# Copying each head's key rows by DMA into cleared planes instead of masking them on GpSimd

**Profiler page.** The page is one execution under the profiler, slowest core; times in us unless marked ns, Lnnn a source line. Parts: engine busy times, 40 slices in busy tenths (PEclk is TensorE's granted clock), DMA queues, the critical chain, the costliest instruction groups (busy, mean ns, idle before and its releaser), DMA issues.

```text
span 1710.3 us, 31730 instructions
## 1 busy us (share of the span) xinstructions
PE 1523.0 (89%) x12113; PEld 761.4 (45%) x12240; DVE 919.2 (54%) x1868; ACT 780.5 (46%) x1743; POOL 430.5 (25%) x523
## 2 busy tenths in 40 slices
PE   6568888887888888886899999999999999999997
PEld 3334444343434443333344444444444444444443
DVE  2368888787878888676653333322333233333332
ACT  1448888787878887775621121112111121112110
POOL 1165555555555555332210000000000000000000
PEclk9889999999999999897999999999999999999999
DMA  9211111111111100205810000000000000000000
GB/s 350 83 53 39 51 51 51 51 51 51 51 51 51 50 26 27 87 26 186 282 51 25 1 25 25 25 7 18 25 25 25 0 25 25 25 0 25 25 13 13
DMA packets 30553, 88.32 MB, mean 52 GB/s; under 512 B 4592, under 2 KB 5360, under 8 KB 30448
## 3 DMA queue, kind: packets, MB, share of 16 engines
q1 hardware_dynamic: 22672, 65.12, 10.9%
q10 hardware_dynamic: 7776, 21.70, 3.3%
HBM read 67.93 MB, written 18.87 MB: 51 GB/s over the span
## 4 chain that ended last, share of the span: by engine, by line
PE 47%; issue 4%; DVE 1%; DMA 1%; ACT 1%; POOL 0%; POOLq 0%; ACTq 0%; DVEq 0%
PE yb L1284 22%; PE ub L1257 22%; PE tb L1269 2%; PE xbank L1232 1%; PE lb L1296 0%; DMA x_tiles<-in_up_w 0%; DMA inv_up_or_beta<-in_up_w 0%; DMA xT<-in_up_w 0%; DVE up_lo L1156 0%; DVE expert_lo L1156 0%; DVE xT L1143 0%; DVE st L1116 0%; DVE down_lo L1156 0%; ACT up_hi L1068 0%; DVE rw L1171 0%
## 5 line engine op out<-in xcount | busy, mean ns | idle before, releaser
L473 ACT ACTIVATE vbd<-tbank 32x128 f32<-32x128 f32 x1024 | 274.0, 268 | 63.0 <-PE tbank L778 40.1
L1257 PE MATMUL ub<-up_hi,xT 128*128 128x512 bf16 x1008 | 238.9, 380 | 4.3 <-issue 3.5
L1284 PE MATMUL yb<-down_hi,hT 128*128 128x512 bf16 x1006 | 236.6, 380 | 5.5 <-issue 4.7
L1149 DVE COPY hT<-tb 128x1024 bf16<-128x1024 bf16 x80 | 55.3, 691 | 288.5 <-PE tb L1269 288.5
L373 POOL TENSOR_SCALAR kz<-kp,headmask 128x528 f32<-128x528 f32 (+1 forms) x256 | 193.9, 777 | 0.0
L1088 ACT ACTIVATE rl<-ub 128x512 f32<-128x512 f32 x64 | 38.1, 596 | 301.5 <-PE ub L1257 301.5
L1049 POOL TENSOR_TENSOR st<-st,neg_half 128x1 f32<-128x1 f32 x16 | 23.4, 1460 | 586.9 <-DVE st L1121 586.9
L1083 ACT ACTIVATE hf<-ub,rw 128x512 f32<-128x512 f32 x16 | 11.0, 687 | 339.5 <-DVE rw L1171 339.5
L1257 PEld LDWEIGHTS ub<-up_hi,xT 128*128 128x128 bf16 x1024 | 98.8, 98 | 117.7 <-issue 4.6
L1284 PEld LDWEIGHTS yb<-down_hi,hT 128*128 128x128 bf16 x1024 | 98.1, 98 | 114.5 <-issue 5.3
L1257 PE MATMUL ub<-up_lo,xT 128*128 128x512 bf16 x512 | 122.2, 382 | 0.0
(11 more groups left out here) (206 smaller groups left out, 2516.2 us busy)
## 6 DMA issues: line engine op xcount, KB each, us to landing
x_tiles<-in_x SPq DMA_DIRECT2D x16, 512.0 KB, 4.4
ctxa<-in_ctx SPq DMA_DIRECT2D x16, 512.0 KB, 5.3
ctxc<-in_ctx SPq DMA_DIRECT2D x16, 512.0 KB, 3.5
x_scratch<-x3o ACTq DMA_DIRECT2D x16, 512.0 KB, 2.8
x_tiles<-x_scratch SPq DMA_DIRECT2D x16, 512.0 KB, 3.3
out<-x_tiles ACTq DMA_DIRECT2D x16, 512.0 KB, 2.7
fc<-in_fc_w SPq DMA_DIRECT2D x1, 2048.0 KB, 15.2
stage<-in_gate_t SPq DMA_DIRECT2D x1, 2048.0 KB, 24.0
```

The lines of the kernel that those rows point to most:

```text
L473: act.activation(vbd[j % 2][k][r, u, :, 0:HD], vwin[r, P * k:P * k + P].rearrange("p (h d) -> p h d", d=HD), ACT.Copy).then_inc(S["vbd_rea ...
L1149: dve.tensor_copy(hT[q][:].rearrange("p a k n -> p (a k n)"), tb[:, q, :]).then_inc(S["hT_copied"], 1)
L1257: ins = pe.matmul(ub[:, (ch + p) % 2, :], xT[p][xa][:, k, :], w[wa][:, k, c0:c0 + HALF], start=(q == 0 and k == 0), stop=(q == 2 and k == ...
L1284: ins = pe.matmul(yb[:, HALF * h:HALF * h + HALF], hT[(ch + p) % 2][:, xa, k, :], w[wa][:, k0 + k, HALF * h:HALF * h + HALF], start=(ch == ...
```

**Timings so far.**

| what | value |
|---|---|
| time, median of 3 runs | 1714.43 us (1714.02 to 1717.05) |
| span of the profiled execution | 1710.3 us |
| last issue of the first half's result store (L535) | 783.4 us |
| busy in all: PE, DVE, ACT, POOL | 1523.0, 919.2, 780.5, 430.5 us |
| busy from 400 to 500 us: PE, DVE, ACT, POOL | 82.09, 82.37, 82.89, 56.78 us |
| masks (L373): count, busy | 256, 193.9 us |
| granted TensorE clock, 400 to 500 us | 0.98 |
| DMA landing, median: x tile, first ctx load, second ctx load (512 KB each) | 4.4, 5.3, 3.5 us |

**Reference program.**

```python
x = x + tanh(g_xattn[0]) * L0_xattn(ctx, ctx, layernorm(x))
x = x + tanh(g_ffn[0])   * L0_ffn(layernorm(x))         # int8-style quantised SwiGLU
x = x + tanh(g_xattn[1]) * L1_xattn(layernorm(x), ctx)  # windowed attention
x = x + tanh(g_ffn[1])   * L1_ffn(layernorm(x))         # second half of the kernel

def L1_xattn(x, cond):          # per tile: x, cond are 128 x 1024
    q, k, v = Wq @ x + bq, Wk @ cond + bk, Wv @ cond + bv
    k, v = pad(k, 8, 7), pad(v, 8, 7)
    dots[h, t, w] = sum_d q[h, d, t] * k[h, d, t + w] * 16 ** -0.5   # w in 0..15
    out[h, d, t] = sum_w softmax(dots)[h, t, w] * v[h, d, t + w]
    return Wo @ out + bo
```

**Modification.** The masks on GpSimd go. GpSimd clears all of `kz` once in step 0 (`kz_clear`), and SyncE copies the 16 rows of each head from `kp` to its plane: 8 copies for `kz0` and 8 for `kz1` per tile, of 16 rows each, with the waits that the masks had on the readers of the previous planes. The copies count 16 each on the semaphores. The loads of x and of the first ctx move: step i issues those of step i+1, ahead of its other transfers.

```diff
@@ SyncE
+                def heads(lo, hi, name):
+                    for h in range(HEADS):
+                        r = slice(HD * h, HD * h + HD)
+                        sp.dma_start(kz[r, h, lo:hi], kp[r, lo:hi]).then_inc(S[name], 16)
+
+                def loads(a, p):
+                    if positive(a - 1):
+                        sp.wait_ge(S["x1_ready"], a - 1)
+                    sp.dma_start(xin[p][:], x[a]).then_inc(S[f"x_in{p}"], 16)
+                    if positive(a - 1):
+                        sp.wait_ge(S["context_done"], a - 1)
+                    sp.dma_start(ctxa[p][:], ctx_in[a]).then_inc(S[f"ctxa_in{p}"], 16)
+
                 def step(i, p, turn):
-                    if A and not (isinstance(i, int) and i == 0):
-                        if positive(a - 1):
-                            sp.wait_ge(S["x1_ready"], a - 1)
-                        sp.dma_start(xin[p][:], x[a]).then_inc(S[f"x_in{p}"], 16)
-                        if positive(a - 1):
-                            sp.wait_ge(S["context_done"], a - 1)
-                        sp.dma_start(ctxa[p][:], ctx_in[a]).then_inc(S[f"ctxa_in{p}"], 16)
+                    if live(a + 1, T):
+                        loads(a + 1, 1 - p)
                     if DD:
                         if positive(d):
                             sp.wait_ge(S["v_done"], d)
                         sp.dma_start(ctxc[:], ctx_in[d]).then_inc(S["ctxc_in"], 16)
+                        sp.wait_ge(S["k_copied"], d + 1)
+                        if isinstance(d, int) and d == 0:
+                            sp.wait_ge(S["kz_clear"], 1)
+                        if C:
+                            sp.wait_ge(S["s_done"], c * NB + 5)
+                        heads(0, KH, "kz0_ready")
+                        if C:
+                            sp.wait_ge(S["s_done"], c * NB + NB)
+                        heads(KH, UP, "kz1_ready")
@@ GpSimd
-                def masks(lo, hi, name):
-                    pool.tensor_tensor(spare[:], half[:], half[:], ALU.add)
-                    for h in range(HEADS):
-                        pool.tensor_scalar(kz[:, h, lo:hi], kp[:, lo:hi], headmask[:, h:h + 1], 1.0, ALU.mult, ALU.mult) \
-                            .then_inc(S[name], 1)
...
                     if isinstance(i, int) and i == 0:
                         mean_a(0)
                         deviation_a(0)
+                        pool.wait_ge(product_stored, 16 * KL)
+                        pool.memset(kz[:].rearrange("p h n -> p (h n)"), 0.0).then_inc(S["kz_clear"], 1)
...
-                        pool.wait_ge(S["k_copied"], d + 1)
-                        if isinstance(d, int) and d == 0:
-                            pool.wait_ge(product_stored, 16 * KL)
-                        if C:
-                            pool.wait_ge(S["s_done"], c * NB + 5)
-                        if positive(d):
-                            pool.wait_ge(S["kz1_ready"], HEADS * d)
-                        masks(0, KH, "kz0_ready")
...
-                    if DD:
-
-                        if C:
-                            pool.wait_ge(S["s_done"], c * NB + NB)
-                        pool.wait_ge(S["kz0_ready"], HEADS * (d + 1))
-                        masks(KH, UP, "kz1_ready")
@@ ScalarE, TensorE
-                                act.wait_ge(S["kz1_ready"], d * HEADS)
+                                act.wait_ge(S["kz1_ready"], d * HEADS * 16)
...
-                        pe.wait_ge(S["kz0_ready"], HEADS * (c + 1))
+                        pe.wait_ge(S["kz0_ready"], 16 * HEADS * (c + 1))
                     if j == 4:
-                        pe.wait_ge(S["kz1_ready"], HEADS * (c + 1))
+                        pe.wait_ge(S["kz1_ready"], 16 * HEADS * (c + 1))
```

More of the change, by code:

```diff
@@ L288, in flamingo @@
                 gu_read tanh_done xsi_scale xsi_rounded qi_ready qiT_done qiT_copied y_done x2_ready
-                xn2_ready q_done q_copied k_done k_copied kz0_ready kz1_ready v_done v_copied vT_done vbd_ready s_done
+                xn2_ready q_done q_copied k_done k_copied kz_clear kz0_ready kz1_ready v_done v_copied vT_done vbd_ready s_done
                 shifted_ready probs_ready probsT_ready pv_done pv_read oc_ready o_done x3_ready x3_stored
```

**Effect.** New time over old: 1.0055, so slower.

The changed kernel takes 1725.20 us (median of 7 runs, 1719.46 to 1728.41) against 1715.22 us (7 runs, 1712.32 to 1717.08) for the kernel before in the same runs: ratio 1.0055, 95% interval 1.004 to 1.007. It is slower by about 10 us; 1707.5 us was forecast, with a range up to 1719.

What follows compares the result with a forecast made beforehand. The prediction took the first half as bound by a ring of four engines, time being won or lost only where VectorE, ScalarE or TensorE holds it up. Sum: 8 - 5 + 4, about 7 us won, 1707.5 us, range 1695 to 1719.

Steps and rivals of the forecast that it cites:

- a ring: First half: four engines work in order; VectorE, ScalarE and TensorE each busy about 82 of 100 us in steady steps.
- the masks act through when GpSimd's two scaling products (xb times inv_gate and xb times inv_up) run: First half: masks are not waited for directly, but decide when GpSimd's products run, and those block VectorE; no size given.
- about 8 us won in four steps: Behind loop turns: products over before VectorE's clamp; 2 us per step, with 0.4 us xb loses to a mask.
- a wait of VectorE for GpSimd of 4.36 us: Pipeline filling: VectorE waits for a product standing behind the masks; that wait goes, perhaps 4 us won.
- less contention later: Ordinary steps: later VectorE work gives back most of L631's delay; 0.5 us net lost in ten steps, 5 us.
- The strongest way to the other side: L631 held 1.4 us in ten steps, copies and x loads delaying loop-turn transfers: about 1720 us; 0.25 for slower by over 0.2%.

**Why the prediction was wrong.**

The forecast was 1707.5 us, a gain of 7 us; measured were 1725.20 us against 1715.22, a loss of 10. A step is counted here from one normalised tile xb to the next. Two steps fill the pipeline, three stand behind a turn of the loop, and the ten others are called ordinary.

- *The engines wait on one another in a ring, which sets the time, and the masks act through when GpSimd's two scaling products (xb times inv_gate and xb times inv_up) run.* Right. The copies were no hindrance: they land 2.0 us after their issue (median), and with the copies and early loads kept but the products held back, the kernel took 1697.42 us, 1.0% less than before.
- *Behind loop turns VectorE's clamp of the activation (L628) is freed of the second product, about 8 us won in four steps.* Right in kind. The clamp had been held up in three such steps, which became 6.3 us shorter, the clamps themselves 4.9 us; where the rest comes from isn't shown. In the fourth, at the loop's entry, the clamp took 0.88 us before, and the step lost 2.2 us like the other ordinary ones.
- *In the filling steps a wait of VectorE for GpSimd of 4.36 us goes, perhaps 4 us won.* Right: 4.0 us. The step right behind them lost 4.1 us, so that by its end nothing was left of it.
- *In an ordinary step the products meet VectorE's multiplication of inter by ii (L631), but less contention later gives most of that back, 0.5 us net, 5 us in ten steps.* This is the step that failed. L631 did meet the second product, and went from 1.06 to 2.52 us, but nearly nothing came back: the ten ordinary steps lost 21.6 us, 2.2 us each.

The main cause of the slowdown is that collision on the path: GpSimd's scaling products, no longer held back by the masks, run while VectorE multiplies inter by ii. Holding them back until that instruction was done took the changed kernel from 1725.20 to 1697.42 us, and putting them ahead of half of the masks in the kernel before, with no DMA copy at all, brought it to 1730.44 us, 0.68% slower than before. The Trainium skill, page "SBUF — State Buffer", section "Who interferes with whom", states that a VectorE instruction with two inputs in SBUF contends with a GpSimd instruction that reads SBUF, and calls the port pair that the two share an exclusive lock. This case agrees: the multiplication has two SBUF inputs; beside products of 2.15 to 2.33 us it took 2.52 us, beside masks of about 0.7 us each 1.06 us, and with neither 0.69 us.

The price was wrong in two places. First, the relief was counted at the wrong place. VectorE's rounding of qi did get cheaper, from 1.28 to 0.38 us, and VectorE made up 0.9 of its 1.31 us there. But TensorE and ScalarE had already waited for the values behind L631: TensorE's wait grew from 0.72 to 2.01 us. A few instructions later VectorE stood waiting for TensorE, 1.32 us late again, and kept that to the end of the step. Timeline of VectorE in an ordinary step, first the kernel before (13.80 us after xb), then the changed one (15.12 us after xb):

```profile
472.36 0.21 DVE L588 RECIPROCAL rden<-pvbank 128x8 f32<-128x8 f32 x1
...
477.63 0.21 DVE L587 RECIPROCAL rden<-pvbank 128x8 f32<-128x8 f32 x1 [0.84 <-PE pvbank L893]
```

The kernel with held-back products shows the same from the other side: there the rounding takes 1.70 us, and the step is still 40.1 us long, against 40.6 before.

Second, the forecast had no term for TensorE's clock. Of the ten ordinary steps, the one right behind the filling lost 4.1 us. Five of the nine others show TensorE's granted clock at 0.50 for a few microseconds right behind the longer wait; they last 42.5 to 43.3 us. The other four stay at full clock and last 41.9 to 42.1 us, against about 40.6 before. So of the loss of such a step, 1.3 us are the block itself, and about another microsecond, in five of nine steps, goes with the lower clock. No run separated the clock from the wait; with the products held back the granted clock is 1.00 in all nine of those steps, as it is in all nine of the kernel before.

The strongest way to the other side had been put at about 1720 us: L631 held its full 1.4 us in ten steps with nothing given back, and the copies and x loads holding up other transfers at the loop turns. The first half of that happened, with the clock on top; copies and loads had no part that the runs show. That this number lies near the measured one is partly luck.

**What to carry to other kernels.**

Work taken off an engine that isn't the bottleneck still changes when its remaining instructions run. Before it is counted as free, each of these should be laid beside the instructions of the engine that it contends with, here GpSimd's products beside VectorE's multiplication, and if they meet on the path, they should be tied to a wait that lets the critical one go first. In this kernel relief counted only ahead of the next instruction that another engine waited for: the 0.9 us that VectorE won behind that point went into its next wait.

**What the runs showed of the hardware that was not expected.**

A wait of TensorE of 2.0 us, where it had been 0.7 us, was followed in five of nine like steps by a granted clock of 0.50, and in the other four by none below 1.00. At 0.50 eight score matmuls took 1.48 instead of 0.84 us and sixteen transposed products 3.62 instead of 1.95 us. And a copy within SBUF of 16 rows of 2 KB took SyncE longer to issue than most loads of 512 KB: 0.59 us (median of the 256 copies), where the three kinds of load that SyncE issues in a step took 0.33 to 0.43 us (medians). A tile's 16 copies took 10.79 us, the wait between the two halves included, as the timeline of the changed kernel shows (the length is that of the whole group):

```profile
462.70 0.33 SPq L345 DMA_DIRECT2D ctxc<-in_ctx  x1
...
490.37 10.79 SPq L328 DMA_DIRECT2D kz<-kp  x16
```

This group ends at 501.16, ahead of the next step's first scores at 510.20, and no wait in the trace is put down to these copies.
